# Graph convolution: edge records sorted on TensorE inside five chunks and sent as runs of eight, and the sort by destination moved into the convolution

### Which function is being tuned?

```python
def _L0_gnn_ref(x, edge_row, edge_col, edge_val, weight_l, bias_l, weight_r, bias_r):
    h = x @ weight_l
    msgs = edge_val[:, None] * h[edge_col]
    agg = jax.ops.segment_sum(msgs, edge_row, num_segments=N)
    out = agg + bias_l
    return out + x @ weight_r + bias_r
...
x = x + _L0_gnn_ref(_layernorm(x, axis=-1), src, dst, edge_weight, ...)
x = x + _L0_ffn_ref(_layernorm(x, axis=-1)[None], ...)[0]
x = x + _L1_gnn_ref(_layernorm(x, axis=-1), edge_index, edge_attr_16, ...)   # edges grouped by dst
x = x + _L1_ffn_ref(_layernorm(x, axis=-1)[None], ...)[0]
```

### Which lines change?

The sorted records are laid out in 420 blocks of 128 edges (before: 220 groups of 256), in which the edges of one bucket and one of five chunks of 78 columns (79 in the last) lie in runs of eight, the rest of a run being blank. Inside a chunk each record is put at its place by TensorE: for each of the 391 columns VectorE makes a one-hot of the target row and two weighted ones of the target slot (for the packed lane and destination, and for the edge weight), and a matmul adds them up in PSUM. ScalarE copies and VectorE decodes the sums, and GpSimd sends the chunk by 10 indirect DMAs of 128 runs, 50 in all in place of 391; they begin when the targets of the last chunk are known. The 25 tiles of nodes are woven into the loop over columns, one after every 15, with two of the four copies per tile moved to ScalarE. The second sort, by destination, with its table and the bfloat16 pieces, moves from `prepare` into `convolve`, cut into parts between its blocks; its 50 copies or updates of PSUM are shared with ScalarE. The convolution's loops are written out, the step of ScalarE that turned indices into integers is gone, the table of buckets is read as packed words, 40 blocks at a time, and VectorE adds to x once per 128 edges instead of once per 256.

```diff
+RUN = 8
+CHUNK = 78
+CHUNKS = EC // CHUNK
+BCOLS = 10
+SLOTS = BCOLS * RUN
+LOCAL_BLOCKS = BCOLS * P
+PER_BLOCK = P // RUN
+U_CONV = 10
+BLOCKS = -(-((E + CHUNKS * NT * (RUN - 1) + NT * (P - RUN)) // P) // U_CONV) * U_CONV
+LANE_BITS = 12
...
+            pool.wait_ge(s_to, 1)
+            runs_of = K["rec_c"].rearrange("(n r) c -> n (r c)", r=RUN)
...
+            for g in range(CHUNKS):
+                pool.wait_ge(s_wcol, g + 1)
+                pool.wait_ge(s_recs, 2 * g + 2)
                 pool.nop(nofuse=True)
...
+                for j in range(BCOLS):
+                    pool.indirect_dma_start(runs_of, bass.IndirectOffsetOnAxis(ap=to_i[:, g, j:j + 1], axis=0),
+                                            recs[:, g, j * RUN:(j + 1) * RUN, :].rearrange("p r c -> p (r c)"), None
+                                            ).then_inc(s_scat, 16)
...
+            for b in range(NT):
+                act.wait_ge(s_sum, b + 1)
+                act.activation(of(tot, b), ps_s[b % NS][:, 0:COLS], ACT.Copy).then_inc(s_tot, 1)
...
+            for col in range(COLS + EVERY):
+                if col % EVERY == 0 and col // EVERY <= NT:
+                    s = col // EVERY
+                    if s < NT:
+                        act.wait_ge(s_xt, s + 1)
+                        wait(act, s_h, s - U_NODE + 1)
+                        act.activation(xt[:, s % U_NODE, :, :], ps_t[:, :, :], ACT.Copy).then_inc(s_xtc, 1)
+                    if s >= 1:
+                        v = (s - 1) % U_NODE
+                        act.wait_ge(s_xadd, s)
+                        wait(act, s_hst[v], 16 * ((s - 1) // U_NODE))
+                        act.activation(of(hout, v), ps_h[:, 0:D], ACT.Copy).then_inc(s_hout, 1)
+                if col in LAST_OF:
+                    g = LAST_OF[col]
+                    act.wait_ge(s_mm, col + 1)
+                    act.activation(of(code_i, g), ps_g[g % 2][:, 0:SLOTS], ACT.Copy).then_inc(s_code, 1)
+                    act.wait_ge(s_blank, 6)
+                    act.activation(recs[:, g, :, 2], ps_g[g % 2][:, SLOTS:2 * SLOTS], ACT.Copy).then_inc(s_wcol, 1)
...
+            for col in range(COLS + EVERY):
+                if col % EVERY == 0 and col // EVERY <= NT:
+                    s = col // EVERY
+                    if s < NT:
+                        pe.wait_ge(s_xn, s + 1)
+                        wait(pe, s_xtc, s)
+                        for k in range(2):
+                            mm = pe.transpose(ps_t[:, k, :], xn[:, s % U_NODE, k * P:(k + 1) * P], ident[:, :])
+                        mm.then_inc(s_xt, 1)
+                    if s >= 1:
+                        v = (s - 1) % U_NODE
+                        pe.wait_ge(s_xtc, s)
+                        wait(pe, s_hout, s - 1)
+                        wait(pe, s_xadd, s - 1)
+                        for k in range(2):
+                            pe.matmul(ps_h[:, :], xt[:, v, k, :], w[:, k, :], start=(k == 0), stop=False)
+                        pe.matmul(ps_h[:, :], K["ones_row"][:, :], bias[:, 1:3, :].rearrange("o a d -> o (a d)"),
+                                  start=False, stop=True).then_inc(s_h, 1)
+                if col < COLS:
+                    g = min(col // CHUNK, CHUNKS - 1)
+                    pe.wait_ge(s_col, col + 1)
+                    if col == STARTS[g] and g >= 2:
+                        pe.wait_ge(s_code, g - 1)
+                        pe.wait_ge(s_wcol, g - 1)
+                    pe.matmul(ps_g[g % 2][:, 0:2 * SLOTS], hot_r[:, col % RING, :],
+                              hot_q[:, col % RING, :, :].rearrange("p f q -> p (f q)"),
+                              start=(col == STARTS[g]), stop=(col in LAST_OF)).then_inc(s_mm, 1)
...
+            for b in range(NT):
+                dve.wait_ge(s_sum, NT + b + 1)
+                for g in range(CHUNKS):
+                    cols = slice(STARTS[g], STARTS[g + 1])
+                    ins = dve.scalar_tensor_tensor(out=cum[:, b, cols], in0=ps_s[(b + NT) % NS][:, cols],
+                                                   scalar=shift[:, b, g:g + 1], in1=cum[:, b, cols],
+                                                   op0=ALU.add, op1=ALU.add)
+                ins.then_inc(s_place, 1)
...
+            def places(g):
+                cols = slice(STARTS[g], STARTS[g + 1])
+                o.did(dve.tensor_tensor(cum[:, :, cols], cum[:, :, cols], onehot[:, :, cols], ALU.mult))
+                o.then()
+                o.did(dve.tensor_reduce(pos[:, cols], cum[:, :, cols].rearrange("p b c -> p c b"), AX.X, ALU.add))
...
+            def targets(g):
+                o.did(dve.tensor_tensor(over[:, :, :],
+                                        lane[:, :].rearrange("p (j o) -> p j o", o=1).to_broadcast([P, BCOLS, NT]),
...
+            def decode(g):
+                dve.wait_ge(s_code, g + 1)
+                o.did(dve.tensor_scalar(of(lane_i, g), of(code_i, g), LANE_BITS, None, ALU.logical_shift_right))
...
+            places(0)
+            for col in range(COLS + EVERY):
+                if col % EVERY == 0 and col // EVERY <= NT:
+                    s = col // EVERY
+                    if s < NT:
+                        wait(dve, s_xt, s - U_NODE + 1)
+                        dve.tensor_scalar(of(xn, s % U_NODE), of(x, s), mean[:, s:s + 1], rstd[:, s:s + 1],
+                                          ALU.subtract, ALU.mult).then_inc(s_xn, 1)
+                    if s >= 1:
+                        dve.wait_ge(s_h, s)
+                        dve.tensor_tensor(of(x, s - 1), of(x, s - 1), ps_h[:, D:2 * D], ALU.add).then_inc(s_xadd, 1)
+                if col < COLS:
+                    g, r = min(col // CHUNK, CHUNKS - 1), col % RING
+                    if g and col == STARTS[g]:
+                        places(g)
+                    if col == STARTS[g] + RING:
+                        targets(g)
+                        if g == CHUNKS - 1:
+                            dve.tensor_copy(to_i[:, :, :], to_f[:, :, :]).then_inc(s_to, 1)
+                    if g and col == STARTS[g] + 2 * RING:
+                        decode(g - 1)
+                    wait(dve, s_mm, col - RING + 1)
+                    dve.tensor_scalar(hot_r[:, r, :], K["iota_f"][:, :], row_f[:, col:col + 1], None, ALU.is_equal)
+                    dve.tensor_scalar(hot_q[:, r, 0, :], K["iota_f"][:, 0:SLOTS], slot_f[:, col:col + 1],
+                                      code[:, col:col + 1], ALU.is_equal, ALU.mult)
+                    dve.tensor_scalar(hot_q[:, r, 1, :], K["iota_f"][:, 0:SLOTS], slot_f[:, col:col + 1],
+                                      wgt[:, col:col + 1], ALU.is_equal, ALU.mult).then_inc(s_col, 1)
+            decode(CHUNKS - 1)
+            bucket_words(dve, o, T, T["ends"]).then_inc(s_word, 1)
...
+            for n in range(BLOCKS // U):
+                wait(sp, s_hot, U * (n - RSLOTS + 1))
+                wait(sp, s_rows[U - 1], 16 * (n - RSLOTS + 1))
+                sp.dma_start(rec[:, n % RSLOTS, :, :], K["rec_c"][n * U * P:(n + 1) * U * P, :]
+                             .rearrange("(k p) c -> p k c", p=P)).then_inc(s_rec[n % RSLOTS], 16)
...
+            for s in range(BLOCKS):
+                n, k, u = s // U, s % U, s % U
                 wait(pool, s_agg, s - U + 1)
-                pool.wait_ge(s_idx, s + 1)
+                if k == 0:
+                    pool.wait_ge(s_rec[n % RSLOTS], 16 * (n // RSLOTS) + 16)
                 pool.nop(nofuse=True)
-                for j in range(SUB):
-                    pool.indirect_dma_start(rows[:, u, j, :], None, K["h_tab"],
-                                            bass.IndirectOffsetOnAxis(ap=idx[:, u, j:j + 1], axis=0)
-                                            ).then_inc(s_rows[u], 16)
-            run_steps(pool, SUPERS, U, 0, gather)
+                pool.indirect_dma_start(rows[:, u, :], None, K["h_tab"],
+                                        bass.IndirectOffsetOnAxis(ap=rec[:, n % RSLOTS, k, 0:1].bitcast(I32), axis=0)
+                                        ).then_inc(s_rows[u], 16)
...
+            for s in range(BLOCKS):
+                u = s % U
+                pe.wait_ge(s_hot, s + 1)
+                pe.wait_ge(s_rows[u], 16 * (s // U) + 16)
                 wait(pe, s_add, s - NB + 1)
-                for j in range(SUB):
-                    mm = pe.matmul(ps[u % NB][:, :], hot[:, u, j, :], rows[:, u, j, :],
-                                   start=(j == 0), stop=(j == SUB - 1))
-                mm.then_inc(s_agg, 1)
-            run_steps(pe, SUPERS, U, 0, aggregate)
+                pe.matmul(ps[s % NB][:, :], hot[:, u, :], rows[:, u, :], start=True, stop=True).then_inc(s_agg, 1)
+                if ONES <= s < ONES + NT:
+                    b = s - ONES
+                    pe.wait_ge(s_onehot, b // FIVE + 1)
+                    wait(pe, s_tot, b - NS + 1)
```

(148 more changed lines are left out.)

468 lines of the change are left out of this document (234 added, 234 removed).

### What does the profiler show before the change?

How to read it: one execution, slowest core, us unless ns; L and a number is a source line. 1 busy time by engine, 2 the same in 40 slices (tenths; PEclk the granted TensorE clock), 3 DMA queues, 4 the chain that set the end, 5 groups by cost and what they waited for, 6 DMA issues and landing times. The chain is left out here.

```text
span 4109.1 us, 60612 instructions
## 1 busy us (share of the span) xinstructions
PE 2239.4 (54%) x14374; PEld 1693.1 (41%) x14375; DVE 2020.4 (49%) x7707; ACT 1100.4 (27%) x3817; POOL 1824.4 (44%) x1851
## 2 busy tenths in 40 slices
PE   2322221254444433303892269999999999541992
PEld 0100000133333222101451148888888888430661
DVE  9200028432233313112103359999899999863543
ACT  0000000000000000000220138787777787310110
POOL 2777770366666555666105413444344444004004
PEclk9655555566666555656996579999999999655996
DMA  5300000233333502010321132222222223232123
GB/s 166 79 8 7 8 6 0 84 90 93 88 91 89 90 14 71 19 49 18 96 66 43 47 105 65 67 71 67 64 67 66 69 71 66 98 113 71 59 64 106
DMA packets 287542, 268.51 MB, mean 65 GB/s; under 512 B 162861, under 2 KB 243371, under 8 KB 286917
## 3 DMA queue, kind: packets, MB, share of 16 engines
q0 software_dynamic: 74848, 146.87, 13.8%
q1 hardware_dynamic: 207718, 114.49, 10.1%
q10 hardware_dynamic: 4736, 4.29, 0.3%
HBM read 197.19 MB, written 68.30 MB: 65 GB/s over the span
## 5 line engine op out<-in xcount | busy, mean ns | idle before, releaser
L1426 POOL DMA_INDIRECT l_rows<-xl_tab,l_ra x440 | 443.9, 1009 | 623.0 <-DMA l_ra<-rec_a 443.6
L663 POOL DMA_INDIRECT c_rows<-h_tab,c_idx x440 | 417.2, 948 | 371.9 <-ACT c_idx L675 187.1
L685 PE MATMUL c_ps<-c_rows,c_hot 128*128 128x256 f32 x880 | 322.7, 529 | 419.1 <-DVE c_hot L705 212.0
L380 POOL DMA_INDIRECT rec_c<-p_stage_r,p_stage_i x390 | 416.1, 1067 | 199.9 <-issue 119.4
L820 POOL DMA_INDIRECT rec_a<-m_stage_r,m_stage_i x390 | 385.2, 988 | 155.3 <-issue 113.6
L685 PEld LDWEIGHTS c_ps<-c_rows,c_hot 128*128 128x128 f32 x880 | 220.9, 265 | 520.7 <-issue 294.8
L1570 DVE CUSTOM_DVE_ANT_0 l_junk<-l_ps_lb,l_pen 128x256 bf16<-128x256 f32 x880 | 318.9, 416 | 48.7 <-DMA xd_buf<-p_zeros 28.8
L713 DVE TENSOR_TENSOR x_sb<-x_sb,c_ps 128x256 f32 x220 | 91.5, 416 | 392.4 <-remote 251.6
L1489 PE MATMUL l_bank_l<-g_att_d,l_rz 128*128 128x4 f32 x1760 | 238.7, 256 | 48.6 <-ACT l_rz L1476 34.4
L1489 PEld LDWEIGHTS l_bank_l<-g_att_d,l_rz 128*128 128x128 f32 x1760 | 221.6, 192 | 59.7 <-ACT l_rz L1476 43.4
L1532 PE MATMUL l_ps_lb<-ident,l_ls 128*128 128x128 f32 x1760 | 239.5, 281 | 9.3 <-DVE l_ls L1578 9.2
(11 more groups left out here) (437 smaller groups left out, 5607.4 us busy)
## 6 DMA issues: line engine op xcount, KB each, us to landing
m_w<-in_L_ffn_w SPq DMA_DIRECT2D x16, 1024.0 KB
rec_a<-p_blank SPq DMA_DIRECT2D x110, 102.0 KB
l_ra<-rec_a SPq DMA_DIRECT2D x220, 51.0 KB
e_w<-in_L_ffn_W SPq DMA_DIRECT2D x16, 512.0 KB, 9.8
xd_buf<-p_zeros SPq DMA_DIRECT2D x7, 1024.0 KB
e_xin<-xd_buf SPq DMA_DIRECT2D x56, 128.0 KB, 2.1
ye_buf<-e_yout SPq DMA_DIRECT2D x56, 128.0 KB, 1.7
c_rows<-h_tab,c_idx POOLq DMA_INDIRECT x440
```

The source lines that it names most:

```text
L380: pool.indirect_dma_start(K["rec_c"], bass.IndirectOffsetOnAxis(ap=stage_i[:, u, k:k + 1], axis=0), stage_r[:, u, k, :], None).then_inc(s_ ...
L663: pool.indirect_dma_start(rows[:, u, j, :], None, K["h_tab"], bass.IndirectOffsetOnAxis(ap=idx[:, u, j:j + 1], axis=0)).then_inc(s_rows[u] ...
L685: mm = pe.matmul(ps[u % NB][:, :], hot[:, u, j, :], rows[:, u, j, :], start=(j == 0), stop=(j == SUB - 1))
L1426: pool.indirect_dma_start(rows[:, u, j, :], None, K["xl_tab"], bass.IndirectOffsetOnAxis(ap=ra[:, u, j, A_SRC:A_SRC + 1].bitcast(I32), axi ...
```

### How fast was the old version?

| | before |
|---|---|
| median of 3 runs | 4099.55 us |
| range of the runs | 4087.61 to 4106.67 us |
| profiled execution | 4110.85 us |
| its span on the core | 4109.1 us |
| mean granted TensorE clock | 0.738 |
| busy: TensorE matmul / VectorE / ScalarE / GpSimd | 2239.4 / 2020.4 / 1100.4 / 1824.4 us |

### Did it help?

The kernel now needs 5.9% less time.

The kernel with the change takes 3867.2 us (median of 10 runs, 3850.9 to 3873.3) where the kernel before takes 4107.4 us (10 runs, 4087.6 to 4125.2): a ratio of 0.941, 95% interval 0.9387 to 0.9433, or 240 us less. The profiled execution after took 3872.67 us.

What follows compares the result with a forecast made beforehand. GpSimd's scatter, then VectorE's second sort bound the old preparation, GpSimd's gathers the convolution; VectorE would bound the new column loop. Gains of 85 and 80 us took 4100 to 3935 us; predicted 3930, range 3820 to 4030.

Steps and rivals of the forecast that it cites:

- 85 us from the preparation: Preparation: a VectorE-bound loop over columns replaces the scatter and second sort, 675 us where 760 stood.
- 80 from the convolution: Convolution: 585 us against 665, paced by GpSimd's gathers, with the sort's VectorE work fitting beside them.
- columns begin at: Start of the preparation: the prelude before the loop over columns grows from 115 to about 130 us.
- 391 columns of one-hots: Column loop: VectorE makes three one-hots per column, at most 0.31 us each, taken as 320 us for all columns.
- 25 node tiles in between: Column loop: VectorE waits for a tile's matmuls every 15 columns, about 6 us each with transposes, 150 us in all.
- places and targets: Preparation: working out the places and targets of the chunks adds some 50 us.
- last sends: End of the preparation: sending the last chunk adds 25 us.
- GpSimd's scatter as the one limit: Old preparation, 115 to 617 us: GpSimd's scatter limits, busy 382 of 502 us, VectorE only 60.
- 420 gathers: Convolution: GpSimd's gathers at 1.27 us each make 533 us, with the sort's 100 us of VectorE work beside them.
- stalls and start: Convolution: 50 us on top of the gathers, given fewer register reads but written-out loops and longer VectorE instructions.
- the old stalls: Old convolution: gathers stall while VectorE waits for the bucket numbers it reads, 251.6 us "remote".
- The rival: Column loop: slow columns and tile stalls make preparation 850 us, convolution gains nothing, about 4190 us; chance of slower 0.07.

### Why was the prediction right, and where its terms were wrong?

The prediction was right: 3930 us forecast, 3820 to 4030, with 0.89 for faster; 3867 us measured. The main cause of the 240 us is the second sort, the one by destination: it took the last 169 us of the preparation, and now runs beside the gathers of the convolution. With it put back into a stage of its own the kernel took 3970.6 us, so hiding it is worth 103 us. In that stage it took 119.9 us, so that its shorter form is worth another 49 us. Everything ahead of it, the sorting of the edge records inside the column loop included, is worth 44 us: in that run the sort began at 548.5 us, before the change at 592.1 (where the scatter's last sends still ran beside it, until about 623). So the column loop is not where most of the time was gained: scatter and node tiles took the 467 us from 125 to 592 us before, and the loop with its last sends takes 460 us, from 91.3 us on. The convolution's own form, without the sort, is worth 40 us (662.0 to 621.7), of which 20 gathers fewer at 1.25 us are 25 us. Some 4 us are left over.

The forecast of 85 us from the preparation and 80 from the convolution was 165; measured were 210 and 15. Two errors of opposite sign left the sum 63 us off; that the time fell inside the range is in part luck.

**The column loop: 675 us forecast for the preparation, 551.3 measured.** Each of its terms came out lower, and one was missing (the last column is worked out from the traces, its last row from the run with the sends held back):

| term | forecast | measured |
|---|---|---|
| columns begin at | 130 | 91.3 |
| 391 columns of one-hots | 320 | 258 |
| 25 node tiles in between | 150 | 110 |
| places and targets | 50 | 37 |
| last sends | 25 | 22 |
| slowed beside the sends | not seen | 33 |

The columns begin early since two pieces of work have left the start: the products and sums that give the places (28 us before, now made chunk by chunk, four of the five inside the loop) and a table of buckets (13 us before, now under 2 us and behind the loop). The largest term, the one-hots, was taken as 0.82 us a column, near the sum of three durations. The trace after shows why that is too much (start, duration, instruction):

```profile
490.40 0.28 DVE L684 TENSOR_SCALAR p_hot_r<-iota_f,p_row_f 128x128 f32<-128x128 f32 x1
490.60 0.31 DVE L685 TENSOR_SCALAR attr_hi<-iota_f,p_slot_f,p_code 128x80 f32<-128x80 f32 x1
490.83 0.32 DVE L687 TENSOR_SCALAR attr_hi<-iota_f,p_slot_f,p_wgt 128x80 f32<-128x80 f32 x1
491.06 0.28 DVE L684 TENSOR_SCALAR p_hot_r<-iota_f,p_row_f 128x128 f32<-128x128 f32 x1
```

Neighbours that don't depend on each other start 0.20 to 0.23 us apart though each lasts 0.28 to 0.32. A column takes 0.66 us, and not the 0.91 us of the three durations: 391 x 0.66 = 258 us. (The row from which the forecast took 0.31 us a one-hot showed this too: 440 of them with a mean of 359 ns kept VectorE busy for 136.2 us, and not for 158.) For the node tiles VectorE waited 89 us for TensorE's matmuls, 24 times, and worked 21 us. One node tile's matmuls measured 3.3 us where the trace before gave 4.9, at granted clocks of 0.76 and 0.56 of full speed (the two levels are 1.2 and 2.4 GHz, and these are means over both): TensorE was busy 270 of 350 us here, and 128 of 467 us before.

**The prediction read GpSimd's scatter as the one limit of the old preparation. It is half of it.** GpSimd was busy 354 of 467 us from 125 to 592 us, but the node tiles beside it ran just as slowly. Before the change they came on VectorE like this (the bracket is the idle time before, and what ended it):

```profile
305.77 0.42 DVE L599 TENSOR_TENSOR x_sb<-x_sb,p_ps_h 128x256 f32 x1 [15.67 <-remote]
...
312.07 0.42 DVE L594 COPY p_xt<-p_ps_t 128x256 f32<-128x256 f32 x1 [5.15 <-remote]
...
327.47 0.42 DVE L599 TENSOR_TENSOR x_sb<-x_sb,p_ps_h 128x256 f32 x1 [14.98 <-remote]
```

About 19.4 us a tile, 465 us from the first tile's end to the last one's, and only then, at 592.1 us, could VectorE start the second sort. The prediction read VectorE as off the path there. This did not put its sum off, since the old 760 us were read from the trace; but the second sort waited for VectorE's tiles, and not for the scatter, which ran on until about 623 us. Whether the scatter made the tiles slow is not shown: that kernel was not run without its scatter.

**The convolution: 585 us forecast, 647 measured.** Two terms were too small. First, 420 gathers were taken at 1.27 us, 533 us; they take 1.058 us and 0.30 us to the next, 570 us. A gather is longer than the old 0.95 us, by 46 us in all, because some of the sort's VectorE instructions stand beside it:

```profile
560.55 2.19 DVE L804 TENSOR_TENSOR room_b<-s_iota_b,s_bkt_f 128x1955 bf16<-128x1955 f32 x1
560.89 2.66 POOL L751 DMA_INDIRECT c_rows<-h_tab,c_rec  x1 [0.31 <-issue]
...
563.86 0.95 POOL L751 DMA_INDIRECT c_rows<-h_tab,c_rec  x1 [0.30 <-PE c_ps L769]
...
567.42 2.19 DVE L804 TENSOR_TENSOR room_b<-s_iota_b,s_bkt_f 128x1955 bf16<-128x1955 f32 x1
568.58 1.84 POOL L751 DMA_INDIRECT c_rows<-h_tab,c_rec  x1 [0.30 <-issue]
```

The gather beside a 2.19 us build of one-hots takes 2.66 or 1.84 us; the one between takes 0.95. With the sort in its own stage the mean was 0.947. Length alone does not do it. The sort's reductions have one input, and a gather beside them is no longer:

```profile
830.77 1.88 DVE L854 TENSOR_REDUCE pos_a<-s_cum 128x39 f32<-128x975 f32 x1
830.98 0.94 POOL L751 DMA_INDIRECT c_rows<-h_tab,c_rec  x1 [0.30 <-issue]
```

The Trainium skill, page "SBUF — State Buffer", section "SBUF: two separate sides", says that VectorE and GpSimd share a port pair which one instruction holds as a whole, VectorE's when it has two inputs in SBUF and GpSimd reads SBUF too. The trace agrees: L804 has two such inputs, and the gather reads its indices from SBUF. Some 39 of the 46 us fall to gathers beside sort instructions with two such inputs (beside the 4.3 us scans up to 4.69 us each), none to those beside the reductions. The other 7 us fall to gathers beside casts, which have one input; what holds those up was not tried.

Second, stalls and start were put at 50 us, and they take 77: some 56 us in which GpSimd waits for a free slot of its ring (the profile's 85 us without the 0.30 us that stand before each gather), 15 us at the two ends, and a few us of longer gaps. The sort is not the cause of those ring waits: with the sort in its own stage the profile has 109 us of them. A ring of twenty did not lower them either (87 us, 3877.9 us in all), though GpSimd was 11 blocks or more ahead nearly all the time. What does is to take the indirect DMAs away: with plain loads by SyncE of as many rows the convolution took 442.5 us, and VectorE's adds waited 1.9 us for "issue" instead of 107.8. So the second term hides a cause that the prediction did not have: beside GpSimd's indirect DMAs the other engines' instructions arrive late. The prediction had put the old stalls down to the bucket numbers that VectorE reads. With these read for 40 blocks at a time instead of ten steps, and the sort apart, the convolution's own form gained only the 40 us above, and the adds still waited 197.8 us for "issue" and "remote".

**The rival, each column at 1.1 us and 9 us of stall a tile (4190 us), did not come.** A column took 0.66 us and a tile 4.4 us (110 over 25). In the 52 us beside the sends of the first four chunks the columns did run that slowly and worse, and it cost 33 us once, not over all 391.

### What carries over to other kernels?

Work of an engine that has a stage to itself is worth its stage when it can be hidden beside a stage that another engine bounds: 119.9 us of sort cost 25 us beside the gathers. Price such a stage by what the bound engine does with company: the gathers grew by 0.11 us each, and taking the sort out again did not end the ring's waits. And where one engine issues indirect DMAs all the time, expect that the other engines' small instructions may arrive at a lower pace, as they did here, and try the same loop with plain loads before lengthening a ring.

### What did the runs show of the hardware?

**Instructions arrive late beside indirect DMAs.** In the stretch of the kernel after in which chunks are sent, one-hots come up to 1.4 us apart instead of 0.22, those of lines 685 and 687 too, which wait for no other engine, and then VectorE starts nothing for 22 us, until the add of line 672:

```profile
457.04 0.32 DVE L685 TENSOR_SCALAR attr_hi<-iota_f,p_slot_f,p_code 128x80 f32<-128x80 f32 x1 [0.90 <-issue]
457.30 0.96 POOL L441 DMA_INDIRECT rec_c<-p_recs,p_to_i  x1 [0.30 <-issue]
458.44 0.35 DVE L687 TENSOR_SCALAR attr_hi<-iota_f,p_slot_f,p_wgt 128x80 f32<-128x80 f32 x1 [1.08 <-issue]
458.56 0.96 POOL L441 DMA_INDIRECT rec_c<-p_recs,p_to_i  x1 [0.30 <-issue]
...
461.25 0.32 DVE L687 TENSOR_SCALAR attr_hi<-iota_f,p_slot_f,p_wgt 128x80 f32<-128x80 f32 x1 [1.08 <-issue]
462.64 0.29 DVE L684 TENSOR_SCALAR p_hot_r<-iota_f,p_row_f 128x128 f32<-128x128 f32 x1 [1.08 <-issue]
...
489.41 0.42 DVE L672 TENSOR_TENSOR x_sb<-x_sb,p_ps_h 128x256 f32<-128x256 f32 x1 [22.15 <-remote]
```

The sends begin at 433.1 us, the lateness at 452.8, and at 489.4 us, 6 us after the last send, all is at full pace again. TensorE and ScalarE are late too: TensorE's columns come 4.2 us apart, and ScalarE's copy at 489.3 us comes 11 us after the transposes that it reads ended (478.1). The add of line 672 comes 7 us after the matmuls that it reads ended (481.9). With the sends held back until the loop's end the same 52.4 us held 54 columns instead of 18.

The Trainium skill, page "Runtime: NRT & Kernel Launch", section "Instruction fetch mechanics", says that an engine's instruction memory is refilled in blocks by a DMA queue of its own, and that the cost of crossing a block is mostly hidden. With plain loads the trace agrees: 33 packets came over the instruction queues in the convolution, and VectorE's adds waited 1.9 us for "issue". Beside 420 indirect DMAs, with 35 packets, they waited 107.8 us. Whether refills are what is late stays open. The kernel before gives a hint against it: its convolution ran in loops, over the same two queues came 3 packets in 662 us,

```profile
q14 instruction: 2, 0.02, 0.0%
q8 instruction: 1, 0.02, 0.0%
```

and its adds still waited 251.6 us for "remote" and 82.4 for "issue". How much of that is its reading of bucket numbers was not measured. Which part of an indirect DMA (its descriptors, its queue, the scattered addresses) delays the others was not tried.

**An indirect DMA of 128 rows has one price here, where no VectorE instruction holds it up.** It held GpSimd for 0.95 to 0.96 us, with 0.30 us to the next, for rows of 1 KB (the gathers with the sort apart, 0.947), of 128 bytes (the sends after) and of 16 bytes (the scatter before, median 0.958; one of these, beside a 10.33 us build of one-hots with two inputs in SBUF, took 11.00 us). Eight records in a run cost no more than one, which is what made 50 sends enough in the new preparation: GpSimd was busy 48 us with them, where the old scatter kept it busy for 354 of the 467 us from 125 to 592 us.
